# The last addition of the output: odd units on GpSimd, even units on VectorE

**Profile.** How to read it: one execution, slowest core, us unless ns; L and a number is a source line. 1 busy time by engine, 2 the same in 40 slices (tenths; PEclk the granted TensorE clock), 3 DMA queues, 4 the chain that set the end, 5 groups by cost and what they waited for, 6 DMA issues and landing times. The chain is left out here.

```text
span 1502.0 us, 43578 instructions
## 1 busy us (share of the span) xinstructions
PE 1297.6 (86%) x17143; PEld 1102.4 (73%) x17143; DVE 1015.9 (68%) x2619; ACT 889.5 (59%) x2064; POOL 568.6 (38%) x553
## 2 busy tenths in 40 slices
PE   7999999979999997998169985799957789888994
PEld 5888999967888895877135553699935667788994
DVE  7799898764444334997867777655559887763446
ACT  4666666643445454987746643566625566625884
POOL 3443333330000002432346660576357334453662
PEclk9999999999999999999589996999977888999997
DMA  6511110039999000431000001122222111012335
GB/s 199 187 37 30 40 25 3 3 69 144 134 137 111 1 1 20 130 105 32 1 22 19 18 6 57 42 74 72 57 62 61 31 36 38 26 36 68 95 89 188
DMA packets 148826, 94.13 MB, mean 63 GB/s; under 512 B 56240, under 2 KB 136625, under 8 KB 148113
## 3 DMA queue, kind: packets, MB, share of 16 engines
q1 hardware_dynamic: 139984, 73.51, 24.9%
q0 software_dynamic: 8640, 17.84, 4.0%
HBM read 51.32 MB, written 39.99 MB: 61 GB/s over the span
## 5 line engine op out<-in xcount | busy, mean ns | idle before, releaser
L1756 POOL DMA_INDIRECT moe_x_rows<-moe_rows,moe_source x71 | 85.6, 1206 | 87.1 <-DVE moe_source L1848 51.5
L439 POOL TENSOR_TENSOR wide_probs<-wide_probs,wide_key_mask 128x512 f32<-128x512 f32 x44 | 64.5, 1484 | 120.0 <-ACT wide_probs L623 120.0
L919 POOL TENSOR_TENSOR attn_col_bd<-attn_col_t,group_mask_sb 128x1024 f32<-128x1024 f32 x32 | 60.6, 1894 | 109.9 <-ACT attn_row_t L1150 109.9
L2464 DVE TENSOR_TENSOR moe_hidden<-banks,moe_gate 128x256 f32<-128x256 f32 x103 | 43.1, 423 | 81.0 <-ACT moe_gate L2661 78.7
L889 POOL MEMSET attn_v_bd<- 128x576 f32 x2 | 1.2, 614 | 250.9 <-POOLq L168 250.9
L2273 POOL DMA_INDIRECT moe_results<-moe_y_rows,moe_until_blocks x71 | 68.7, 968 | 49.7 <-issue 29.7
L2076 POOL DMA_INDIRECT moe_rows<-moe_xhat,moe_slot x64 | 62.2, 972 | 60.4 <-DVE moe_slot L2401 41.4
L3280 ACT ACTIVATE moe_router<-banks,moe_rb_sb 128x512 f32<-128x512 f32 x64 | 41.4, 689 | 63.1 <-PE banks L3413 45.5
L2226 POOL DMA_INDIRECT moe_until_blocks<-moe_results,moe_slot x64 | 60.9, 951 | 43.7 <-POOLq L168 25.6
L2885 PE MATMUL banks<-moe_xb_t,moe_until_blocks 128*128 128x128 f32 x568 | 75.1, 276 | 0.0
L2885 PEld LDWEIGHTS banks<-moe_xb_t,moe_until_blocks 128*128 128x128 f32 x568 | 69.0, 192 | 0.0
(11 more groups left out here) (464 smaller groups left out, 4331.7 us busy)
## 6 DMA issues: line engine op xcount, KB each, us to landing
moe_rows<-route_empty_sb SPq DMA_DIRECT2D x8, 2624.0 KB, 26.3
attn_ctx<-in_ctx_t SPq DMA_DIRECT2D x48, 128.0 KB, 2.2
moe_until_blocks<-moe_rows SPq DMA_DIRECT2D x71, 66.0 KB, 1.9
moe_pack_sb<-in_moe_pack SPq DMA_DIRECT2D x8, 578.0 KB, 3.9
moe_results<-moe_y_rows SPq DMA_DIRECT2D x71, 64.0 KB, 1.5
moe_w_sb<-in_moe_w SPq DMA_DIRECT2D x2, 2048.0 KB, 7.2
moe_until_back<-moe_results SPq DMA_DIRECT2D x16, 256.0 KB, 5.6
moe_pack_sb<-in_moe_pack SPq DMA_DIRECT2D x9, 384.0 KB, 4.5
```

The lines of the kernel that those rows point to most:

```text
L439: nc.gpsimd.tensor_tensor(some, some, keys, ALU.mult).then_inc(masked, 1)
L919: nc.gpsimd.tensor_tensor(col_bd[:], col_t[u.parity][:].unsqueeze(1).to_broadcast(shape), w["group_mask"][:].unsqueeze(2).to_broadcast(sha ...
L1756: nc.gpsimd.indirect_dma_start(x_rows[b % GATHERS][:], None, rows, bass.IndirectOffsetOnAxis(ap=source[:, b:b + 1], axis=0)).then_inc(gath ...
L2464: nc.vector.tensor_tensor(hidden[m % DEEP][:].rearrange("p f t -> p (f t)"), hid_bank[m % DEEP][:, hid_cols:2 * hid_cols], gate[m % DEEP][ ...
```

**Timings so far.**

| | before |
|---|---|
| time, median of 3 runs | 1497.95 us (1496.8 to 1506.26) |
| profiled execution, own time | 1503.85 us |
| profiled execution, span | 1502.0 us |
| mean granted TensorE clock | 0.934 of full speed |
| busy: PE, VectorE, ScalarE, GpSimd | 86%, 68%, 59%, 38% |

**Task.**

```python
x = x + _L3_xattn_ref(_layernorm(x), ctx_1024, ctx_1024, ...)
x = x + _L3_ffn_ref(_layernorm(x), ...)

def _L3_ffn_ref(x, router_w, experts_bias, w1, w3, w2, sw1, sw3, sw2):
    xf = x.reshape(b * l, d)
    shared_out = (silu(xf @ sw1) * (xf @ sw3)) @ sw2
    logits = xf @ router_w.T + experts_bias
    rw, sel = jax.lax.top_k(logits, 2)
    rw = jax.nn.softmax(rw)
    cw = (jax.nn.one_hot(sel, 8) * rw[..., None]).sum(axis=1)
    eo = jax.nn.silu(einsum('td,edh->teh', xf, w1)) * einsum('td,edh->teh', xf, w3)
    return einsum('te,teh,ehd->td', cw, eo, w2) + shared_out
```

**Patch.** The second addition of units 1, 3, 5 and 7 is made by GpSimd, behind its last scatter, once VectorE has signalled the first sum; VectorE makes that of units 0, 2, 4 and 6 as before. SyncE waits for each unit on the signal of the engine that made it, and stores the units in the same order.

```diff
+        summed_pool = signal("added_pool")
...
                 for u in range(UNITS):
-                    sp.wait_ge(summed, u + 1)
+                    sp.wait_ge(summed_pool if u % 2 else summed, u // 2 + 1)
                     part = slice(u * UNIT, (u + 1) * UNIT)
                     sp.dma_start(out.rearrange("(t p) c -> p t c", p=P)[:, part], core.x[:, part]).then_inc(stored, DMA_INC)
...
                         y_rows[b % GATHERS][:], None).then_inc(scattered[b % GATHERS], DMA_INC)
+                for u in range(1, UNITS, 2):
+                    part = slice(u * UNIT, (u + 1) * UNIT)
+                    pool.wait_ge(half_summed, u + 1)
+                    nc.gpsimd.tensor_tensor(core.x[:, part], core.x[:, part], y_in[:, 1, part], ALU.add).then_inc(summed_pool, 1)
...
                     ins.then_inc(half_summed, 1)
-                    dve.wait_ge(half_summed, u + 1)
-                    nc.vector.tensor_tensor(core.x[:, part], core.x[:, part], y_in[:, 1, part], ALU.add).then_inc(summed, 1)
+                    if u % 2 == 0:
+                        dve.wait_ge(half_summed, u + 1)
+                        nc.vector.tensor_tensor(core.x[:, part], core.x[:, part], y_in[:, 1, part], ALU.add).then_inc(summed, 1)
```

**Outcome.** About level: a run takes 0.43% more time than it did.

| | before | after |
|---|---|---|
| time, median of 28 runs each | 1500.51 us (1490.96 to 1510.13) | 1506.88 us (1499.53 to 1525.62) |
| ratio, 95% interval | | 1.0043 (1.0026 to 1.0060) |
| span of the profiled execution | 1502.0 us | 1502.8 us |

What follows compares the result with a forecast made beforehand. VectorE was taken to set the pace of the last 15 us; 1.3 us saved in units 3 and 5, less GpSimd's slower last addition, left 0.7: 1497.95 - 0.7 = 1497.3 us, range 1494.0 to 1502.0.

Steps and rivals of the forecast that it cites:

- those of units 3 and 5: Last 15 us, VectorE: additions ahead of unit 7's first sum that it sheds, claimed to give 1.3 us.
- GpSimd's slower last addition: Unit 7's last addition: 1.30 us on GpSimd against 0.69 on VectorE, ending at 1498.6 instead of 1499.31.
- the starting point: Time of the kernel before, from which the forecast subtracts its gain: 1497.95 us.
- within 1%: Whole kernel's time: a change of no more than 1% either way, given a chance of 0.97.
- from the issue of the last store to the end nothing changes: End of the kernel: the stretch from 1499.70 to 1502.0 us was claimed to keep its length.
- VectorE's first sum of the last unit: Unit 7 on VectorE: claimed to start at about 1496.05, behind ScalarE's 1495.49, and to end at 1497.2.
- strongest way to slower: GpSimd and VectorE slow each other: last addition 1.48 us, units 4 and 6 stretched 1 us; end 0.5 later, 1498.5.
- not over 3: GpSimd's earlier additions: claimed to have over 3 us between them and to delay no store.
- the signal between the engines: Ahead of GpSimd's last addition in unit 7: estimated at some 0.1 us.
- ScalarE isn't the limit: Last 15 us: ScalarE needs 1.33 us a unit and is through at 1495.49, before VectorE begins the last unit.

**Why the prediction was wrong.**

The prediction expected 0.7 us less: VectorE sheds four additions of 0.69 us, of which those of units 3 and 5 count for 1.3 us, and GpSimd's slower last addition gives half of it back. Measured were 6.4 us more (1500.51 to 1506.88 us, ratio 1.0043, interval 1.0026 to 1.0060). Of the 9.6 us between the forecast 1497.3 and 1506.88, 2.6 are the starting point: the three runs of the kernel before that were known had a median of 1497.95 us, all 28 one of 1500.51. The other 7.0 us are the mechanism: about 0.7 forecast as a gain, and 6.4 lost. The stretch from the first load of the expert results to the end of the kernel, the tail, grew by 5.4 us in the two traces, from 22.5 to 27.9, and the interval's 3.9 to 9.0 us contains that. Nothing in the rest of the kernel is needed to explain the time, though a small difference there isn't excluded. That the time stayed within 1%, as expected, is no merit of the reasoning: the change touches some 20 us of 1500.

**The main cause is GpSimd's closing drain, 3.6 of the 5.4 us.** The step that failed first is the prediction's statement that from the issue of the last store to the end nothing changes: this stretch was 2.3 us before and 5.9 us after. The prediction rests on rows of busy time only; a drain isn't counted as busy and is in none of them. Every engine has one at the end of the last block, and here GpSimd's lasts 7.4 us: it takes in the last operation and about 6.1 us behind it. Before, it began at 1476.9 us, beside the last scatter, and ended 18 us before the end of the kernel. An idle engine was not free: its idle time hid this drain. The change gives GpSimd an addition in the last unit, so the drain begins at 1495.2 and ends at 1502.6, 3.6 us after the stores had landed (1499.0). Two runs show it. The kernel before, with nothing added but a fill of 0.1 us on GpSimd behind the last first sum, took 1506.93 us against 1501.11 for the kernel before, run beside it (ratio 1.0035, 1.0013 to 1.0057), and its span ended 3.3 us behind the landing of the stores (0.2 in the kernel before), 3.1 of them the drain. The changed kernel with an explicit drain behind the last scatter took 1501.88 us (ratio 0.9995, 0.9970 to 1.0021): the early drain lasted 7.37 us beside the loads, the closing one 1.36, addition included.

**The second cause is the blocking, about 1.2 us of the tail and 2.6 us against the forecast.** The prediction had VectorE's first sum of the last unit start at 1496.05, 16.5 us behind the first load; it started 19.1 us behind it, and at 17.9 in the kernel before. The saving of 0.69 us an odd unit is real, but while GpSimd makes its addition of 1.3 us, the one operation of VectorE that has started behind it stands still until it is done: 1.35 us instead of 0.345. So an odd unit gives 0.7 us and its follower loses 1.0; a pair of units takes 3.83 us instead of 3.55. The prediction did name this as its strongest way to slower, but gave it a third on top of two units (1 us), and no more than 0.5 us in sum; it was 1.0 us in each of units 2, 4 and 6. By its own numbers GpSimd's additions would also have stood 2.9 us apart and not over 3, which changes nothing: none of them but the last delayed the end. In the kernel with all additions on VectorE, two idle additions by GpSimd on unused buffers made the four sums behind each take 2.14 us instead of 1.13, and the tail 24.7 us instead of 22.5 (one trace each); fills of 0.96 us in their place, which read nothing, stretched no operation of VectorE (tail 22.8). The Trainium skill, "SBUF — State Buffer", section "SBUF: two separate sides", gives the rule: VectorE and GpSimd share a port pair as an exclusive lock for a whole instruction, and a VectorE operation with two inputs in the buffer takes it only against a GpSimd operation that reads the buffer. The trace agrees, 1.35 us against 0.345 behind an addition and no change beside a fill.

In sum the last addition ended 1.8 us later in the tail (21.6 us instead of 19.8). The 0.6 us beside the blocking are the addition itself, 1.26 us on GpSimd for 0.69 on VectorE. That term was right (1.30 forecast), as were the cost of the signal between the engines (0.08 us from 1495.12 to 1495.20, 0.1 forecast) and that ScalarE isn't the limit (done at 1490.2, VectorE at 1495.1).

With GpSimd at units 1 and 3 only, the kernel took 1501.18 us (ratio 1.0012, 0.9982 to 1.0041) and the tail 23.9 us: the drain was hidden again (over at 1493.2, stores landed at 1496.2), and part of the blocking stayed (unit 4's sums still lost 1.0 us, unit 2's 0.2).

The times resolve the drain only. What the blocking costs is read from the lengths of single operations and from tails, and 1 or 2 us lie inside the intervals of the timed runs. What isn't shown is what the drain waits for. In the trace of the kernel before, those ends of blocks that follow a row of scatters or gathers issued by GpSimd have drains of 7.35 and 7.38 us; the others last 0.84, 1.25 and 4.63 us, the last of them with an operation of 4.52 us under way. That fits work left by such transfers, and so does the fact that it is paid once. It doesn't shrink with time, though: begun over 20 us behind the last scatter, it still went on for 6.1 us behind the operation before it. No run took the scatters away, so the cause of its length stays open.

**What to carry to other kernels.**

Before giving work to an idle engine near the end of a kernel, or of a block at whose end the engines wait for one another, look up its closing drain in the instructions of the block's end. Where it is long, as here behind GpSimd's own scatters, try a drain ahead of the new work, where the engine is idle anyway, or leave the engine alone. VectorE's additions with both operands on chip and GpSimd's did not run side by side here: to move one from the first to the second pays only if its time on GpSimd can lie beside VectorE's waits or operations of another kind. And a wait at a block's end should be traced to the drain that ended last, not to the engine that the row names.

**What the runs showed of the hardware.**

- GpSimd's first drain behind its row of scatters ends 6.1 to 6.2 us behind the operation that stands just ahead of it, in all seven traces: a scatter of 0.97 us (7.35 us in all), an addition of 1.26 (7.42), an addition stretched to 1.77 (7.91), a fill of 0.1 (6.2). More than 20 us of waiting behind the last scatter had not made it shorter. The next drain takes only as long as the operation under way (1.36 us for one of 1.26).
- VectorE's three-operand sum of 128x128 took 1.35 us instead of 0.345 when GpSimd's addition had begun 0.11 us earlier, and GpSimd's addition took 1.76 instead of 1.3 us when VectorE's of 0.69 us had begun 0.06 us earlier. Whichever began second was held up.
- A fill of 128x1024 by GpSimd (0.96 us) and VectorE's additions ran side by side with no loss.
